# An expert layer on one core: a routing count, one weight split and the last expert's output columns put in another order

## What was changed

Four places. `count_rows`, two small matmuls that count the chosen rows of each expert, is issued by PE at block 5 of expert 0 in place of block 4. The split of piece 1 of expert 3 is listed at block 2 of expert 2 in place of block 1; DVE's code for block 2 does `combine` of expert 1 ahead of the block's splits. `second` of a narrow expert behind a wide one waits for the first of the two sums of `combine` alone, since it writes one bank. In the last expert, `second`, the high and low rows, the scatter, the sums and the stores run on two halves of 256 columns, each half of the product in a bank of its own.

```diff
-          2: {1: [(3, 1)], 3: [(3, 2)], 4: [(3, 3)], 5: [(3, 4)], 7: [(3, 5)]},
+          2: {2: [(3, 1)], 3: [(3, 2)], 4: [(3, 3)], 5: [(3, 4)], 7: [(3, 5)]},
...
+        def last_bank(h, b):
+            return 7 - b if h == 0 else b
... SP
-            for b in range(TB):
-                sp.wait_ge(s_macc, TB * NX - TB + b + 1)
-                sp.dma_start(tok_view(out)[:, b, :], macc[:, b, :]).then_inc(s_out, 16)
-            sp.wait_ge(s_out, 16 * TB)
+            for h in range(2):
+                for b in range(TB):
+                    sp.wait_ge(s_macc, TB * NX - TB + TB * h + b + 1)
+                    sp.dma_start(tok_view(out)[:, b, h * TOK:(h + 1) * TOK], macc[:, b, h * TOK:(h + 1) * TOK])\
+                        .then_inc(s_out, 16)
+            sp.wait_ge(s_out, 16 * 2 * TB)
... ACT
-            rows_hi(NX - 1)
+            need(act, s_cs, TB * turn_of[NX - 1])
+            for h in range(2):
+                act.wait_ge(s_Y if h == 0 else s_h2, ND + 1 if h == 0 else HB * NX)
+                nc.scalar.activation(yh[0:tokens[NX - 1], 0, h * TOK:(h + 1) * TOK],
+                                     ps[0:tokens[NX - 1], 4 + h, 0:TOK], ACT.Copy, scale=1.0 / WSC)\
+                    .then_inc(s_yh, 1)
... DVE
-            rows_lo_out(NX - 1)
-            combine(NX - 1)
+            for h in range(2):
+                n, half = tokens[NX - 1], slice(h * TOK, (h + 1) * TOK)
+                dve.wait_ge(s_yh, turn_of[NX - 1] + 1 + h)
+                V.scalar_tensor_tensor(yl[0:n, 0, half], ps[0:n, 4 + h, 0:TOK], 1.0 / WSC, yh[0:n, 0, half],
+                                       ALU.mult, ALU.subtract).then_inc(s_yl, 1)
+            for h in range(2):
+                half = slice(h * TOK, (h + 1) * TOK)
+                for b in range(TB):
+                    dve.wait_ge(s_cs, TB * (turn_of[NX - 1] + h) + b + 1)
+                    V.scalar_tensor_tensor(macc[:, b, half], ps[:, last_bank(h, b), 0:TOK],
+                                           comb[:, b, SEQ[NX - 1]:SEQ[NX - 1] + 1], macc[:, b, half],
+                                           ALU.mult, ALU.add).then_inc(s_macc, 1)
... PE, second(e, b)
-                        need(pe, s_macc, TB * e)
+                        need(pe, s_macc, TB * e - (tokens[e] <= P))
...
+                if e == NX - 1:
+                    for q in range(2):
+                        for h, w in ((hh, 0), (hh, 1), (hl, 0)):
+                            last = mm(ps[0:tokens[e], 4 + q, 0:TOK], h[:, b % 4, 0:tokens[e]],
+                                      w2(e, b)[w][:, q * TOK:(q + 1) * TOK],
+                                      start=(b == 0 and h is hh and w == 0), stop=(b == HB - 1 and h is hl))
+                        if b == HB - 1 and q == 0:
+                            last.then_inc(s_Y, 1)
+                    last.then_inc(s_h2, 1)
+                    return
...
-            routing = {(0, 4): count_rows, (1, 3): number_rows, (2, 4): turn_places}
+            routing = {(0, 5): count_rows, (1, 3): number_rows, (2, 4): turn_places}
...
-            scatter(NX - 1)
+            pe.wait_ge(s_placed, 1)
+            pe.wait_ge(s_macc, TB * (NX - 1))
+            for h in range(2):
+                pe.wait_ge(s_yl, turn_of[NX - 1] + 1 + h)
+                for b in range(TB):
+                    for t in (yh, yl):
+                        last = mm(ps[:, last_bank(h, b), 0:TOK],
+                                  placeT[0:tokens[NX - 1], SEQ[NX - 1] - ND, b * P:(b + 1) * P],
+                                  t[0:tokens[NX - 1], 0, h * TOK:(h + 1) * TOK], start=(t is yh), stop=(t is yl))
+                    last.then_inc(s_cs, 1)
```

## The program it belongs to

```python
x = x + attention(layernorm(x), ctx)      # 256 rows against 25,088 keys, width 512
x = x + conv_mix(layernorm(x))            # x @ W1 + causal_conv(x) @ W2 + bias
def ffn(xf):                              # xf = layernorm(x): 256 tokens x 512
    shared = sum(silu(xf @ sw1[i].T) * (xf @ sw3[i].T) @ sw2[i].T for i in range(2))
    rw, sel = top_k(xf @ router_w.T + expert_bias, 2)
    combine = softmax(rw) scattered to 8 experts        # two experts a token
    for e in range(8):                                  # hidden width 1024
        out += combine[:, e:e+1] * (silu(xf @ w1[e].T) * (xf @ w3[e].T) @ w2[e].T)
    return out + shared
x = x + ffn(layernorm(x))
```

## The kernel as it stood

| what | before |
|---|---|
| median of 3 runs (lowest, highest) | 831.89 us (829.9, 832.25) |
| the profiled execution: its own time, its span | 831.7 us, 829.9 us |
| busy: PE, DVE, ACT | 805.0, 676.3, 490.8 us (97%, 81%, 59%) |
| mean granted TensorE clock | 0.997 |
| ACT's high part of a weight piece (L583), mean of 52 | 1,904 ns |
| DVE's and ACT's 128x256 operations in the experts (L1022, L630) | 0.41 to 0.42 us |
| last `combine` ends; span ends | 827.44 us; 829.9 us |

### Profiler output for the unedited kernel

How to read it: one execution, slowest core, us unless ns; L and a number is a source line. 1 busy time by engine, 2 the same in 40 slices (tenths; PEclk the granted TensorE clock), 3 DMA queues, 4 the chain that set the end, 5 groups by cost and what they waited for, 6 DMA issues and landing times.

```text
span 829.9 us, 14270 instructions
## 1 busy us (share of the span) xinstructions
PE 805.0 (97%) x5322; PEld 462.5 (56%) x5322; DVE 676.3 (81%) x1070; ACT 490.8 (59%) x729; POOL 85.9 (10%) x116
## 2 busy tenths in 40 slices
PE   7899999999999999999999999999899999999997
PEld 7444444444444444444444444456667676778665
DVE  2988888887888887888887887489898978986974
ACT  2865666566656656656656655250756675866662
POOL 3234222222211331000000000000000000000000
PEclk9999999999999999999999999999999999999999
DMA  8998998887888887889887784420837977876710
GB/s 325 301 287 292 286 285 281 275 264 224 241 256 285 273 254 237 243 273 283 263 250 235 232 245 122 158 90 26 343 131 314 346 264 281 328 263 235 274 46 26
DMA packets 123710, 199.93 MB, mean 241 GB/s; under 512 B 106768, under 2 KB 106768, under 8 KB 108560
## 3 DMA queue, kind: packets, MB, share of 16 engines
q1 hardware_dynamic: 123664, 199.32, 73.8%
HBM read 173.08 MB, written 0.52 MB: 209 GB/s over the span
## 4 chain that ended last, share of the span: by engine, by line
PE 68%; DVE 16%; ACT 5%; DMA 5%; issue 4%; SPq 1%; DVEq 0%; ACTq 0%
PE ps L1138 21%; PE ps L1108 20%; PE ps L1295 15%; PE ps L1314 9%; DVE cTl L728 4%; DMA rawN<-ctx_nat_dram 2%; DVE cNl L733 2%; ACT prob L515 2%; DVE cm L739 2%; DVE t L885 2%; DMA land<-wmats_dram 2%; ACT ph L512 1%; DVE acc L764 1%; DVE pl L750 1%; DMA wraw<-wexp_dram 1%
## 5 line engine op out<-in xcount | busy, mean ns | idle before, releaser
L1138 PE MATMUL ps<-cNh,pTh 128*128 128x512 f16 x392 | 148.6, 379 | 1.8 <-DMA pTl<-pl 1.8
L1138 PE MATMUL ps<-cNl,pTh 128*128 128x512 f16 x392 | 148.6, 379 | 0.0
L1138 PE MATMUL ps<-cNh,pTl 128*128 128x512 f16 x392 | 148.6, 379 | 0.0
L509 ACT ACTIVATE alpha<-dm 128x1 f32<-128x1 f32 x56 | 11.4, 203 | 191.8 <-DVE dm L745 191.8
L728 DVE TENSOR_TENSOR cTl<-rawT,cTh 128x896 f16<-128x896 f32 x112 | 120.6, 1119 | 4.2 <-ACT cTh L496 4.2
L733 DVE TENSOR_TENSOR cNl<-rawN,cNh 128x1024 f16<-128x1024 f32 x112 | 123.3, 1103 | 0.1
L750 DVE TENSOR_TENSOR pl<-prob,ph 128x896 f16<-128x896 f32 x56 | 61.4, 1096 | 71.8 <-ACT prob L515 71.8
L838 DVE SCALAR_TENSOR_TENSOR wl<-wraw,wh 128x2048 f16<-128x2048 f32 (+1 forms) x53 | 118.5, 2242 | 0.1
L583 ACT ACTIVATE wh<-wraw 128x2048 f16<-128x2048 f32 x52 | 98.7, 1904 | 11.8 <-PE ps L1138 9.9
L496 ACT ACTIVATE cTh<-rawT 128x896 f16<-128x896 f32 x112 | 99.7, 944 | 1.7 <-DMA rawT<-ctx_t_dram 1.7
L500 ACT ACTIVATE cNh<-rawN 128x1024 f16<-128x1024 f32 x112 | 99.7, 942 | 1.3 <-PE ps L1138 0.9
(11 more groups left out here) (218 smaller groups left out, 1223.4 us busy)
## 6 DMA issues: line engine op xcount, KB each, us to landing
wraw<-wexp_dram SPq DMA_DIRECT2D x60, 1024.0 KB, 5.7
rawT<-ctx_t_dram SPq DMA_DIRECT2D x28, 1792.0 KB, 7.4
rawN<-ctx_nat_dram SPq DMA_DIRECT2D x28, 1792.0 KB, 12.0
land<-wmats_dram SPq DMA_DIRECT2D x8, 512.0 KB, 12.8
wts<-wmats_dram SPq DMA_DIRECT2D x2, 1024.0 KB, 9.1
pTh<-ph SPq DMA_TRANSPOSE x56, 3.0
pTl<-pl SPq DMA_TRANSPOSE x56, 3.1
rawN<-x_dram SPq DMA_DIRECT2D x2, 256.0 KB, 2.8
```

The costliest lines, as they stand in the source:

```text
L1138: last = mm(psO[:, b, :], p[:, t, b * P:(b + 1) * P], k[:, par, t], start=(t == 0 and p is pTh and k is cNh), stop=(t == KT - 1 and p is pTl))
```

## Expected

PE was taken to bound the experts, so only its stops and the chain behind its last product could be won: 1.1 + 0.8 + 0.2 + 1.0 = 3.1 us off, giving 828.7 us, between 826.9 and 830.4.

## Timing with the edit

The edit hardly moved the run time (-0.37%).

| what | before | after |
|---|---|---|
| median of 15 runs each (lowest, highest) | 831.46 us (829.9, 832.92) | 828.78 us (826.81, 832.07) |
| ratio, 95% interval | | 0.9963 (0.9953 to 0.9973) |
| the profiled execution: its own time, its span | 831.7 us, 829.9 us | 829.35 us, 827.6 us |
| start of the router's matmuls to the first `second` of expert 1 | 39.70 us | 38.39 us |
| first `first` of expert 2 to its first `second` | 8.50 us | 7.38 us |

The kernel is faster: by the ratio 3.1 us (0.0037 of 831.46), by the interval between 2.2 and 3.9 us. The forecast sum was 3.1 us.

A forecast was written before the change was run, and what follows sets the result against it.

The forecast's parts named there:

- The count: At the router's count, PE waits 1.10 us on `chosen`; issuing the count a block later takes 1.1 us off.
- Expert 2: Ahead of expert 2's first `second`, PE starts 1.1 us sooner; a later `hl` probably takes back 0.3: 0.8 us off.
- The next narrow expert: The narrow expert after expert 2 loses its stop of 0.20 us: 0.2 us off.
- The tail: Behind the last product, half copies and subtractions take about 0.4 us each, four half sums 0.35: 1.0 us off.
- The strongest way to the other side: DVE's lag in expert 2 delays several `hl` and expert 3's weights, four stores in a row return the tail's gain: 832.5 us.

## Review

### Why the prediction was right, and where a size was off

The kernel became 3.1 us faster (831.46 us times 1 - 0.9963; by the interval 2.2 to 3.9). TensorE bounds the experts, and it lost its stop at the count of the chosen rows, a net 0.69 us of its stop in expert 2 and the 0.20 us at the next narrow expert; and the chain behind its last product became 0.6 us shorter. The largest part is the count: moved alone it made the kernel 1.1 us faster (ratio 0.9987, 0.9977 to 0.9998), and in that trace TensorE took 1.31 us less for the stretch around it. With the narrower wait alone (the first `second` of expert 2, and of the next narrow expert, waits only for the sum that reads the one bank it writes) the kernel was 0.7 us faster (0.9991, 0.9981 to 1.0001), with the halves of the last expert alone 0.6 us (0.9993, 0.9982 to 1.0004). These two intervals reach 1, so the two sizes rest on the traces.

- *The count: 1.1 us off, since TensorE stands 1.10 us waiting for the list of chosen rows and is needed nowhere soon after.* The mechanism held. Between the router's matmuls and the first `second` of expert 1 TensorE took 1.31 us less. That is more than the recorded stop: the groups of four products ahead of it start 0.44 us apart with records of 0.60 us, so 0.16 us of the lost time lie under the last record, and the product behind the two small matmuls follows them after 0.05 in place of 0.10 us. The size is not a constant. VectorE started the list 10.96 to 10.97 us after ScalarE's copy of one weight piece in all six executions looked at (in five of them that copy had waited for the piece's transfer), and the four that kept the count in its place stopped for 1.10, 1.22, 1.41 and 1.62 us, by how early TensorE came. In the profile after, TensorE came 0.5 us later than in the one before, so those two profiles show only 0.8 us of it.
- *Expert 2: making the high and low part of one weight piece a block later (moving the split) frees not the whole stop of 1.64 us but 1.1, since ScalarE's high part moves too and holds up the `silu` ahead of the sums; VectorE's lag returns 0.3 at a later low part: 0.8 off.* The trace has 1.12 won, 0.43 returned, 0.69 net, and the late operand is the low part that was named. With ScalarE's high part left in its old place both stops vanished and expert 3 began another 0.87 us sooner after expert 2's start (15.25 against 16.12 us), so the mechanism is shown. The credit was put wrong, though: the prediction reckoned with both edits and booked the gain on the split. With the narrower wait alone, the split unmoved, expert 3 began 16.16 us after expert 2's start, against 16.12 with both and 16.81 before, so the wait alone is enough for the gain. What the split would give without it was not run; an estimate is 0.4 us, since the second sum ends 0.66 us after the first and the 0.39 us on `hl` would take up most of that. ACT and VectorE execute in the order of the program, as the Trainium skill says ("Perfetto Trace Analysis", section "Tensor Engine Instruction (MATMUL, LD_WEIGHTS)": "ACT/DVE/GPSIMD are strict FIFO"); the trace agrees: the `silu` came at 654.60, when the 1.89 us copy ahead of it was nearly through, and at 651.88, right behind TensorE's product, where the copy was moved away.
- *The next narrow expert: 0.2 off.* It came: with the narrower wait alone its first `second` starts without a stop.
- *The tail: halves of 0.4 us for copy and subtraction, four half sums of 0.35, 1.0 off.* This is the term that was mis-sized: the tail gave 0.6 us. The wait from the last product to the first sum shrank from 2.06 to 1.17 us, where 1.03 was forecast, and the sums took 1.66 us where 1.40 was forecast and 1.41 was the time of the two whole ones. The records of one sum, from the answers on its line, min/median/max ns, of the kernel before and of the changed one:

```profile
L1051 DVE SCALAR_TENSOR_TENSOR macc<-ps,comb,macc x20: 735/742/752, 629.1 to 826.7; 128x512 f32<-128x512 f32 x20
```

```profile
L1092 DVE SCALAR_TENSOR_TENSOR macc<-ps,comb,macc x4: 474/474/483, 823.5 to 824.7; 128x256 f32<-128x256 f32 x4
```

  A half takes 474 ns and not 371: 256 columns more take 268 ns, which leaves, as an estimate from the two widths, 206 ns in a record that do not depend on the width. Records overlap, so a row of sums pays less than that for each: the halves start 0.39 to 0.40 us apart, the whole ones 0.67, and the two additional sums made the row 0.25 us longer, 0.12 each. The Trainium skill has the same shape: VectorE's operations on SBUF sources carry "a fixed cost per instruction", which many small tiles pay each ("VectorE: DVE Perf Modes", section "The TRN2 errata — SBUF-src ops pay a fixed extra latency per instruction"). The fixed term measured there on a copy within SBUF is about 150 cycles, at 0.96 GHz an estimate of 156 ns; the 206 ns in a record here are more, the 0.12 us in a row less. Faster sums alone would have won little more (an estimate): the four stores took 1.81 us to issue in a row, and the last one was issued at 825.35, 0.22 us after the last sum, where the last of two whole ones came 0.03 us after it.
- *The strongest way to the other side: VectorE's lag holds up the weights of expert 3, four stores in a row return the tail's gain.* The lag stayed within expert 2, one stop of 0.39 us. The row of stores held the last one back by 0.2 us, but the halves landed 0.3 us sooner after their issue: from the last sum to the end of the span it is 2.5 us with two stores and with four.

Added up by the traces the parts give 1.3 + 0.7 + 0.2 + 0.6 = 2.8 us, against 3.1 forecast: the count gave 0.2 more, expert 2 0.1 less and the tail 0.4 less. That the times came out at 3.1 us, as forecast, is luck within an interval of 2.2 to 3.9.

### What to carry to other kernels

A stop of the bounding engine on something small and not urgent is best removed by asking for it later: here one block later cost nothing and was the largest gain of the change. Before moving a piece of work that two engines share, look at what each half then stands in front of; with VectorE's half moved and ScalarE's left, expert 3 began another 0.9 us sooner, while moving both earned nothing over a narrower wait. When halving a tail's operations, price the half by the fixed part of an instruction plus half of the rest, not by half of the whole, and count the time that the stores behind them need to be issued.

### What had not been expected of the hardware

Splitting the last expert's product into 256-column matmuls cost TensorE nothing visible: six of them start 0.11 us apart and take 0.65 to 0.66 us a block, as three of 512 columns 0.22 us apart did. A store of 128 KB (256 of the 512 columns) takes SyncE's queue longer to issue than one of 256 KB (353 to 448 ns, median 440, against 348), but lands a little sooner (median 1.8 against 2.1 us).
